# Two cost constants of the list scheduler that orders a fused linear-attention layer

### What does this kernel compute?

```python
x = x + attn(layernorm(x), Wq, Wk, Wv, Wo)
x = x + einsum('bsi,oi->bso', layernorm(x), sign(weight))
# x is (8, 4096, 1024) float32; attn has 16 heads of 64:
q, k = rope(q), rope(k); q, k = elu(q) + 1, elu(k) + 1
def step(carry, qkv):          # causal, over the 4096 tokens
    K_sum = K_sum + k_t
    KV = KV + k_t[..., :, None] * v_t[..., None, :]
    num = einsum('bhd,bhde->bhe', q_t, KV)
    den = maximum(einsum('bhd,bhd->bh', q_t, K_sum), EPS)
    return (K_sum, KV), num / den[..., None]
# then Y @ Wo.T
```

### Which lines change?

The default costs that the scheduler uses for matmuls are other numbers. No instruction is added, removed or altered; the order on each engine is worked out anew, and the waits with it.

```diff
-MMC = float(os.environ.get("MMC", 56))
-YMC = float(os.environ.get("YMC", 32))
+MMC = float(os.environ.get("MMC", 70))
+YMC = float(os.environ.get("YMC", 70))
```

### What did one profiled run look like?

One profiled execution on the slowest core, in us unless ns is written; L12 is line 12 of the kernel. 1 busy time (PEld: TensorE's weight loads), 2 busy tenths in 40 slices (PEclk: granted clock), 3 DMA queues, 4 the chain that ended last, 5 costly groups with the idle time before them and its releaser, 6 DMA issues.

```text
span 1194.0 us, 33640 instructions; the slowest of 8 cores (1185.6 to 1194.0 us)
## 1 busy us (share of the span) xinstructions
PE 912.6 (76%) x13571; PEld 840.5 (70%) x13571; DVE 679.7 (57%) x1514; ACT 498.9 (42%) x991; POOL 152.9 (13%) x139
## 2 busy tenths in 40 slices
PE   1428878778887877887877788888778887877885
PEld 1428777767776766877776687777767777776774
DVE  5225555566555556655556665555666555556653
ACT  2135434444543344443434445344444534344441
POOL 1201110011111001111101111110011111001110
PEclk9658888879988778988878898888789888878986
DMA  9871011011101001100100110110011001001000
GB/s 169 142 115 37 19 38 35 22 37 37 37 20 37 22 35 37 37 20 37 37 19 37 37 37 20 37 36 22 35 37 38 26 31 37 28 28 37 19 20 19
DMA packets 15144, 46.77 MB, mean 39 GB/s; under 512 B 1424, under 2 KB 1424, under 8 KB 14992
## 3 DMA queue, kind: packets, MB, share of 16 engines
q1 hardware_dynamic: 9504, 33.62, 7.9%
q0 software_dynamic: 5488, 11.01, 6.0%
HBM read 38.86 MB, written 16.78 MB: 47 GB/s over the span
## 4 chain that ended last, share of the span: by engine, by line
PE 44%; DVE 27%; issue 14%; DMA 10%; ACT 3%; DVEq 1%; POOL 0%; ACTq 0%; SPq 0%; POOLq 0%
PE att L496 9%; PE pjC L496 9%; PE pjB L496 9%; PE pjA L496 9%; DVE junkV L404 4%; DVE Asb L629 4%; DVE ln L441 4%; PE ptr L448 4%; DVE x L712 4%; DMA xs<-x 4%; DMA wk<-wkT 3%; DMA wf<-wfT 2%; PE kv L638 2%; ACT YT L700 2%; DVE kT L485 2%
## 5 line engine op out<-in xcount | busy, mean ns | idle before, releaser
L526 POOL TENSOR_TENSOR rA<-qev,tabS_s 128x512 bf16<-128x512 bf16 x32 | 37.0, 1157 | 882.5 <-ACT qev L510 841.5
L700 ACT COPY YT<-ptr 128x512 bf16<-128x512 bf16 x64 | 34.3, 588 | 244.2 <-PE ptr L692 244.2
L448 PE MATMUL ptr<-ident_s,ln 128*128 128x128 bf16 x512 | 54.0, 268 | 64.2 <-DVE ln L441 64.2
L496 PE MATMUL att<-wo,YT 128*128 128x128 bf16 x544 | 95.4, 261 | 7.4 <-ACT YT L700 7.4
L496 PE MATMUL pjA<-wo,YT 128*128 128x128 bf16 x544 | 95.9, 262 | 6.6 <-ACT YT L700 6.6
L496 PE MATMUL pjC<-wo,YT 128*128 128x128 bf16 x480 | 83.6, 259 | 22.1 <-ACT YT L700 22.1
L448 PEld LDWEIGHTS ptr<-ident_s,ln 128*128 128x128 bf16 x512 | 43.9, 124 | 69.3 <-issue 69.3
L496 PE MATMUL pjB<-wo,YT 128*128 128x128 bf16 x480 | 84.1, 260 | 5.7 <-ACT YT L700 5.7
L496 PE MATMUL att<-wq,ln1T 128*128 128x128 bf16 x512 | 70.5, 226 | 6.5 <-DMA wq<-wqT 6.5
L692 PE MATMUL ptr<-ident_s,Ysb 128*128 128x128 bf16 x256 | 42.5, 294 | 41.6 <-DVE r16a L677 36.8
L496 PEld LDWEIGHTS pjC<-wo,YT 128*128 128x128 bf16 x480 | 54.5, 119 | 23.4 <-issue 23.4
(11 more groups left out here) (152 smaller groups left out, 2967.2 us busy)
## 6 DMA issues: line engine op xcount, KB each, us to landing
xs<-x SPq DMA_DIRECT2D x32, 512.0 KB, 3.6
out<-outb SPq DMA_DIRECT2D x32, 512.0 KB, 2.6
wq<-wqT POOLq DMA_DIRECT2D x1, 2048.0 KB, 22.6
wk<-wkT POOLq DMA_DIRECT2D x1, 2048.0 KB, 34.0
wv<-wvT POOLq DMA_DIRECT2D x1, 2048.0 KB, 46.2
wo<-woT POOLq DMA_DIRECT2D x1, 2048.0 KB, 15.9
wf<-wfT POOLq DMA_DIRECT2D x1, 2048.0 KB, 25.0
tabS_s<-tabS POOLq DMA_DIRECT2D x1, 256.0 KB, 26.3
```

Source lines behind the costliest of these rows:

```text
L448: s.add("tensor", lambda e, i=i: e.transpose(ptr[:, i * 128:(i + 1) * 128], src_sb[:, i * 128:(i + 1) * 128], ident[:]), reads=[src_res, " ...
L496: s.add("tensor", lambda e, o=o, i=i, pj=pj, off=off, lsb=lsb, w_sb=w_sb: e.matmul(pj[:, off:off + 128], lsb[:, i * 128:(i + 1) * 128], w_ ...
L526: s.add("gpsimd", lambda e: e.tensor_tensor(out=rAv, in0=HI, in1=Sb, op=ALU.mult), reads=[src_res, "tabS"], writes=["rA"], tag=f"{tag}_rA")
L700: s.add("scalar", lambda e, hb=hb: e.copy(YT[:, hb * 512:(hb + 1) * 512], ptr[:, hb * 512:(hb + 1) * 512]), reads=["ptr"], writes=["YTA" i ...
```

### How long did it take before?

| | before |
|---|---|
| time, median of 2 runs | 1192.98 us (1191.8 to 1194.16) |
| the profiled execution: its own time | 1195.89 us |
| its span on the slowest core | 1194.0 us |
| spans of the 8 cores | 1185.6 to 1194.0 us |
| mean granted TensorE clock of the cores | 0.830 to 0.838 |
| TensorE matmuls busy | 912.6 us (76%), 13571 of them |
| VectorE busy | 679.7 us (57%) |
| ScalarE busy | 498.9 us (42%) |
| GpSimd busy | 152.9 us (13%) |
| chain that ended last | PE 44%, DVE 27%, issue 14%, DMA 10% |

### What was expected?

TensorE bridges a vector chain between the output projection and the second layernorm's transposes, with VectorE nearly full; lost filler adds 41 us, about half taken off: 1193 + 20, near 1213 us, range 1178 to 1245.

### Faster or slower?

The edit cost 3.1% of the run time.

| | before | after |
|---|---|---|
| time, median | 1194.25 us (10 runs) | 1230.93 us (11 runs) |
| ratio to before | | 1.0314, 95% interval 1.0282 to 1.0346 |
| profiled execution, its own time | 1195.89 us | 1231.8 us |
| spans of the 8 cores | 1185.6 to 1194.0 us | 1224.5 to 1230.1 us |
| mean granted TensorE clock | 0.830 to 0.838 | 0.875 to 0.887 |

In some executions the cores of one die run at a lower granted clock and take longer; these are left out of all ratios.

A forecast was written before the change was run, and what follows sets the result against it.

The forecast's parts named there:

- Fewer fillers, more stall: Transposes of the second layernorm: 22 of 111 matmuls bridging the vector chain drop out, adding 1.3 us stall a chunk, 41 us.
- Some vector work may fall behind the normalisation: Second layernorm's vector chain: one or two k rotation operations of 0.4 to 0.5 us move later, returning half the loss.
- The strongest way to the other side: Second layernorm's chain: all rotation and the next chunk's sum (1.2 us) leave, the 1.5 us wait vanishes; 32 x 0.7 us less, 1170 us.
- the waits around attention hang on the reuse of banks and on q, k and mask, and I leave them as they are: Attention: its waits were taken as unchanged by the new order, with no term in the forecast time.

### Why the time fell in the range although the mechanism was wrong

The prediction was 1213 us in a range of 1178 to 1245; measured were 1194.25 us before and 1230.93 after, so the loss is 36.7 us where 20 were forecast. It came by another way than the one the prediction went, so that the time lies in the range is luck.

**The main cause.** The cost constants slowed matmuls only in the scheduler's model, and what cost time on the chip is mostly what this did to the orders on VectorE and ScalarE. In the attention a normalisation of 0.80 us, which nobody needs before the attention of the next chunk is over, came between the last mask of the scores and the first denominator; from the first mask to that denominator it took 2.40 us and now takes 3.12, in 29 chunks. With this one operation moved behind the last division and all else as changed, the kernel took 1215.2 us in place of 1230.9: 15.8 of the 36.7 us lost. With MMC at 70 and YMC still at 32, which gives the same place to the normalisation, it took 1215.1 us. So YMC accounts for 15.8 us on top of MMC, and MMC for the other 21.

**The rest, about 21 us, is located for the larger part.** From the first residual of the output projection to the first copy of kT, the transposed k, core 1 takes 16.35 us a chunk, 15.96 before: 0.39 x 31 = 12 us. By the medians of the eight cores it is 16.35 against 15.88, or 15 us; some 6 us are not located. The whole difference lies in VectorE's work up to the end of the rotation of k, where it hardly rests in either kernel. The instructions are the same, and two of them changed in length: rC, the first product of VectorE for k, takes 1333 ns, 473 before, because it now runs beside a product of GpSimd, and the second normalisation, which did so before, takes 813, 1209 before: 0.46 us net. The reason is the order on ScalarE: the copies of k out of PSUM stand behind two activations that wait for VectorE (first copy 4.92 us after the residual, 3.56 before), and GpSimd starts on k later. With the first copy of k alone put back in time, the last rotation operation for k started 11.24 us after the residual, 11.61 in the changed kernel and 11.21 before, and rC took 474 ns; so the late copy is shown to be what lengthens the rotation. But the kernel as a whole took 1244.6 us. TensorE got the matmuls of v earlier and stood still for 1.5 us a chunk at the transposes of the second layernorm. In 10 of 25 chunks this cost the first copy of kT only 0.1 us (15.99 us, and 15.88 in such chunks of the kernel before); in 15 the granted clock behind it fell, to 0.58 in one read, and that copy came at 16.74. Why the clock falls in one chunk and not in the next stays open. A run that put another VectorE operation beside GpSimd made that one longer instead and took 1215.0 us.

**"Fewer fillers, more stall": the first half is right, the second is wrong for this kernel.** The prediction said that 22 of the 111 matmuls ahead of the transposes of the second layernorm would drop out, at 58 ns each 1.3 us of stall a chunk and 41 us in all. 31 dropped out. But TensorE's wait for the normalised tile fell from 64.2 to 26.0 us over the run, since that tile is ready 5.85 + 0.81 = 6.7 us after the first residual in a chunk read, where it was 6.99 + 1.36 = 8.4 us. That 41 us is near the 36.7 measured is chance. The wait grew in no run by what was forecast: with the new TensorE and ScalarE orders and the old VectorE order it was 66.7 us, and with only k's copy put in time 66.3 us.

**"Some vector work may fall behind the normalisation" was right in kind.** It was not the rotation of k, which stood behind the normalisation in the kernel before too, but the sum of a later chunk's first layernorm (1.21 us; the prediction calls it the next chunk's sum). The prediction took half of the loss off for this and came to 1213 us; nothing in the runs shows that half.

**The strongest way to the other side had half of its condition met, and the consequence is wrong.** It said that if all the rotation and this sum left the chain ahead of the normalisation, the wait of 1.5 us would vanish and the time would fall to 1170 us. The sum left, the rotation of q stayed, and the wait fell to 0.2 us a chunk, yet nothing was gained. TensorE stood still at the banks of v instead (61.5 us for the four banks, 20.2 before), and at the transposes of k (46.8 us, before 6.0). The last wait costs nothing by itself: the transposes of k wait in both kernels until ScalarE has copied the transposed q out of their bank, and start 3.4 us after ScalarE begins the exponential of k in both; before, TensorE had the matmuls of the running sum to fill that time.

**The step that failed** is "the waits around attention hang on the reuse of banks and on q, k and mask, and I leave them as they are". This is where 15.8 us came from. The constants change priorities on all queues, and the stretch with the longest chain of short hand-overs was not looked at for what could be placed into it. Nor was the order on ScalarE, from which the other 12 to 15 us come. A second error lies under the sum: idle time of TensorE was priced one for one in a stretch that VectorE filled for 7.67 of 8.8 us. With the first copy of k alone put back ahead of the two activations TensorE waited 1.5 us there and, where the clock stayed up, the copy of kT came 0.1 us later than in the kernel before.

### What carries over to other kernels?

A cost given to one engine in a list scheduler reorders the other engines' queues too; after such a change compare the queues operation by operation, and look first for long, unurgent work inside chains of short dependent steps. In an in-order queue an operation that waits holds up ready work behind it, so a copy that frees a bank belongs ahead of an activation whose input is still to come, yet whether that pays depends on what the freed engine can do next: here putting that copy first made the kernel 13.7 us slower. Take the queues of one schedule as a set: exchange single operations, not whole queues, when a cause is to be isolated.

### What was not expected of the hardware?

VectorE and GpSimd hold each other up by nearly whole instructions. In the changed kernel rC starts at 648.28 us beside a GpSimd product that runs to 649.36 us, and ends at 649.64, 0.28 us after it, where it takes 0.41 us with GpSimd at rest. GpSimd's first product, from 646.81, starts beside a normalisation that had begun on VectorE, and grew from 1166 to 1416 ns on average. The GpSimd rows of the changed kernel:
```profile
646.81 1.43 POOL L526 TENSOR_TENSOR rA<-kev,tabS_s 128x512 bf16<-128x512 bf16 x1 [3.48 <-ACT kev L510]
648.21 1.15 POOL L528 TENSOR_TENSOR rB<-kev,tabS_s 128x512 bf16<-128x512 bf16 x1
```
The sum with an accumulator, junkV, ran beside the first of them in 1.21 us, no longer than elsewhere. With the product rC moved away, qphi, the last operation of q's feature map, took 1988 ns in its place, where it takes 1211. The Trainium skill, "SBUF — State Buffer", section "Who interferes with whom", says that a VectorE instruction with two inputs in SBUF contends with a GpSimd instruction that reads SBUF, and that a tensor_scalar which writes out its accumulator is not among those that take the shared port pair; these rows agree with both.

A higher mean clock did not mean a faster kernel. TensorE's granted clock rose from 0.830 to 0.838 before to 0.875 to 0.887, while the time grew by 3.1%; the stretch from the copy of the transposed attention output to the first residual, where TensorE works longest without a break, took 10.33 us before and 10.30 after. And with the first copy of k alone put back in time, the same work after the same pause got a clock of 1.00 in one chunk and of 0.58 in the next.
